# Grouped attention with its output projection inside the same loop, in 32-bit form and summed in PSUM

### What does this kernel compute?

```python
def attention(x, wq, wk, wv, wo):          # H, KV, HD = 16, 4, 128
    q = (x @ wq).reshape(b, s, H, HD)
    k = (x @ wk).reshape(b, s, KV, HD)
    v = (x @ wv).reshape(b, s, KV, HD)
    q = apply_rope(q, cos, sin)
    k = apply_rope(k, cos, sin)
    k = jnp.repeat(k, rep, axis=2)
    v = jnp.repeat(v, rep, axis=2)
    scores = jnp.einsum('bqhd,bkhd->bhqk', q, k) / np.sqrt(HD)
    scores = jnp.where(causal[None, None], scores, jnp.finfo(scores.dtype).min)
    probs = jax.nn.softmax(scores, axis=-1)
    out = jnp.einsum('bhqk,bkhd->bqhd', probs, v).reshape(b, s, H * HD)
    return out @ wo                        # wo: 2048 x 256
```

### What was edited?

`grouped_kv` now also loads all of `wq` and `wo`, 2 MB each, and splits the whole of `wq` once: the high half on ScalarE ahead of the values, the low half on GpSimd behind the keys. `grouped_attention` goes batch by batch and in a batch head by head, wholly unrolled, and reads `wq` and the values where they lie, with no transfers of its own. The output of a unit is saved as 32-bit numbers to a buffer of two and multiplied by that head's `wo` at once, one 32-bit matmul of 128 tokens x 256 columns for each tile; the sum over the heads of a batch stays in two PSUM banks, which are added to `u` after the batch's last head. Those two banks come out of the scores' four. In a step the products with the values now come last. `project_out` is no longer called here (another layer still uses it).

```diff
@@ grouped_kv
         def load(sp):
...
+            sp.dma_start(wq[:, :, :], wq_d.rearrange("(c p) n -> p c n", p=P)).then_inc(wq_in, 16)
+            sp.dma_start(mem.wo[:, :, :], wo_d.rearrange("(h p) n -> p h n", p=P)).then_inc(wo_in, 16)
...
         def _(act):
...
+            act.wait_ge(wq_in, 16)
+            for c in range(DC):
+                nc.scalar.activation(mem.wq_hi[:, c, :], wq[:, c, :], ACT.Identity).then_inc(wq_hi_ready, 1)
...
         def _(pool):
...
+            for c in range(DC):
+                pool.wait_ge(wq_hi_ready, c + 1)
+                nc.gpsimd.tensor_tensor(mem.wq_lo[:, c, :], wq[:, c, :], mem.wq_hi[:, c, :].bitcast(F32),
+                                        ALU.subtract).then_inc(wq_ready, 1)
+            pool.wait_ge(wq_ready, DC)
+            pool.wait_ge(wo_in, 16)
@@ grouped_attention
-    TILES = BATCH * TPB
-    SDEEP = 4
-    QB, AB, SB, TB = 0, 1, 2, 6
-    LAG, OUT = 3, 8
+    UNITS = BATCH * HEADS
+    TILES = UNITS * TPB
+    SDEEP, PDEEP, QDEEP = 2, 6, 2
+    QB, AB, SB, TB, OB = 0, 1, 2, 4, 6
+    LAG, PV, SAVED, OUT = 3, 8, 11, 13
...
-            def split(h):
-                dve.wait_ge(w_hi_ready, h + 1)
-                nc.vector.tensor_tensor(w_lo[:, :, :], raw, w_hi[:, :, :].bitcast(F32), ALU.subtract).then_inc(w_ready, 1)
...
+            def rotation(n):
+                m, i = n // TPB, n % TPB
+                if i >= 2:
+                    m, part = m + 2, i - 2
+                else:
+                    m, part = m + 1, i + 2
+                if 2 <= m < UNITS:
+                    rotate(m, part)
...
+            def collect(n):
+                m, i = n // TPB, n % TPB
+                if m % HEADS == HEADS - 1 and i % 2:
+                    dve.wait_ge(out_done, n + 1)
+                    t = TPB * (m // HEADS) + i - 1
+                    nc.vector.tensor_tensor(acc[:, t:t + 2, :], acc[:, t:t + 2, :],
+                                            ps[:, OB + i // 2, :].rearrange("p (t n) -> p t n", t=2),
+                                            ALU.add).then_inc(out_saved, 1)
...
+            steps((LAG + 1, save), (0, maximum), (1, shares), (0, rotation), (OUT + 1, collect))
...
+            def save_output(n):
+                m = n // TPB
+                if n % TPB == 0:
+                    act.wait_ge(a_done, n + TPB)
+                    if m >= 2:
+                        act.wait_ge(out_done, TPB * (m - 1))
+                    nc.scalar.activation(a[:, m % 2, :], ps[:, AB, :], ACT.Identity).then_inc(a_saved, 1)
+            steps((LAG, save), (0, exponent), (SAVED, save_output))
...
+            def score(n):
+                m, i = n // TPB, n % TPB
+                b, g, bank = m // HEADS, m % HEADS // REP, SB + n % SDEEP
+                if i == 0:
+                    pe.wait_ge(q_ready, m + 1)
+                if n >= SDEEP:
+                    pe.wait_ge(p_ready, n - SDEEP + 1)
...
+            def output(n):
+                m, i = n // TPB, n % TPB
+                h = m % HEADS
+                if i == 0:
+                    pe.wait_ge(a_saved, m + 1)
+                if h == 0 and m and i % 2 == 0:
+                    pe.wait_ge(out_saved, i // 2 + 1)
+                T.matmul(ps[:, OB + i // 2, (i % 2) * D:(i % 2 + 1) * D], a[:, m % 2, i * P:(i + 1) * P], mem.wo[:, h, :],
+                         start=h == 0 and i % 2 == 0, stop=h == HEADS - 1, skip_group_check=True).then_inc(out_done, 1)
+            for m in range(2):
+                project(m)
+            steps((0, score), (LAG, transpose), (0, projection), (OUT, output), (PV, products))
@@ grouped_attention_layer
-            grouped_attention(core, mem, wq_d)
-            project_out(core, mem.at, mem.wo, core.u)
+            grouped_kv(core, mem, norm1_d, wq_d, wk_d, wv_d, wo_d, rope_d)
+            grouped_attention(core, mem, core.u)
```

More of the change, by code:

```diff
@@ L695, in rope_product, with grouped_kv @@
     return nc.vector.tensor_tensor(crossed[H:P, :], src[0:H, :], sin[0:H, :], ALU.mult)
-def grouped_kv(core, mem, norm1_d, wk_d, wv_d, rope_d):
+def grouped_kv(core, mem, norm1_d, wq_d, wk_d, wv_d, wo_d, rope_d):
     nc, ps = core.nc, core.ps
@@ L705, in grouped_kv @@
         lo = [st.sb("wk_lo", [P, DC, KV * P], F32R), st.sb("wv_lo", [P, DC, KV * P], F32R)]
+        wq = st.sb("wq", [P, DC, wq_d.shape[1]])
         straight = st.sb("straight", [P, 2, SEQ])
         crossed = st.sb("crossed", [P, 2, SEQ])
+        wq_in, wo_in, wq_hi_ready, wq_ready = st.sem("wq_in"), st.sem("wo_in"), st.sem("wq_hi_ready"), st.sem("wq_ready")
         w_in = [st.sem("wk_in"), st.sem("wv_in")]
@@ L777, in _, with grouped_attention @@
                 last.then_inc(v_done, 1)
-def grouped_attention(core, mem, wq_d):
+def grouped_attention(core, mem, acc):
     nc, ps = core.nc, core.ps
-    HEADS = wq_d.shape[1] // P
+    HEADS = mem.wo.shape[1]
     REP = HEADS // mem.kt.shape[1]
-    TILES = BATCH * TPB
-    SDEEP = 4
-    QB, AB, SB, TB = 0, 1, 2, 6
-    LAG, OUT = 3, 8
-    with Stage(core) as st:
[L796 to L812, removed]
+    UNITS = BATCH * HEADS
[3 more added lines that the diff above has]
+    LAG, PV, SAVED, OUT = 3, 8, 11, 13
+    with Stage(core) as st:
+        qt = st.sb("qt", [P, QDEEP, SEQ])
+        straight = st.sb("straight", [P, 2, SEQ])
+        crossed = st.sb("crossed", [P, 2, SEQ])
+        prob = st.sb("prob", [P, PDEEP, SEQ])
+        pt_hi = st.sb("pt_hi", [P, 2, TPB, SEQ], F32R)
+        pt_lo = st.sb("pt_lo", [P, 2, TPB, SEQ], F32R)
+        a = st.sb("a", [P, 2, SEQ])
+        shift = st.sb("shift", [P, PDEEP, 1])
+        total = st.sb("total", [P, PDEEP, 1])
+        share = st.sb("share", [P, PDEEP, 1])
         q_done, q_turned, q_ready = st.sem("q_done"), st.sem("q_turned"), st.sem("q_ready")
@@ L817, in grouped_attention @@
         a_done, a_saved = st.sem("a_done"), st.sem("a_saved")
+        out_done, out_saved = st.sem("out_done"), st.sem("out_saved")
         block = st.block()
@@ L821, in keys, with steps @@
             return (n % TPB + 1) * P
[L823 to L836, removed]
+        def steps(*lags):
+            for n in range(TILES + OUT + TPB):
                 for back, step in lags:
@@ L838, in remaining @@
                     if 0 <= n - back < TILES:
[L839 to L881, removed]
@@ L883, in _, with norm @@
+                        step(n - back)
         @block.gpsimd
         def _(pool):
-            def norm(h, n):
-                pool.wait_ge(share_ready, TILES * h + n + 1)
-                d = n % SDEEP
+            def norm(n):
+                pool.wait_ge(share_ready, n + 1)
+                d = n % PDEEP
                 nc.gpsimd.tensor_tensor(prob[:, d, 0:keys(n)], prob[:, d, 0:keys(n)],
                                         share[:, d, :].to_broadcast([P, keys(n)]), ALU.mult).then_inc(p_normed, 1)
-            def head(h, left):
-                for n in range(TILES):
-                    norm(h, n)
@@ L896, in _ @@
-            heads(pool, head)
+            steps((0, norm))
         @block.vector
         def _(dve):
-            def rotate(h, b, part):
-                if part in (0, 3):
-                    settle(dve)
[L904 to L910, removed]
-                else:
[L912 to L915, removed]
@@ L917, in split @@
-            def split(h):
-                dve.wait_ge(w_hi_ready, h + 1)
-                nc.vector.tensor_tensor(w_lo[:, :, :], raw, w_hi[:, :, :].bitcast(F32), ALU.subtract).then_inc(w_ready, 1)
[L922 to L927, removed]
-                                        negate=True).then_inc(shift_ready, 1)
@@ L930, in shares, with rotate @@
[L930 to L940, removed]
+            def rotate(m, part):
+                if part == 0:
+                    dve.wait_ge(q_done, m + 1)
+                d = m % 2
+                if part < 3:
+                    last = rope_product(nc, part, straight[:, d, :], crossed[:, d, :], ps[:, QB, :],
+                                        mem.rope[:, 0, :], mem.rope[:, 1, :])
+                    if part == 2:
+                        last.then_inc(q_turned, 1)
+                else:
+                    settle(dve)
+                    if m >= QDEEP:
+                        dve.wait_ge(s_done, TPB * (m - QDEEP + 1))
+                    nc.vector.tensor_tensor(qt[:, m % QDEEP, :], straight[:, d, :], crossed[:, d, :], ALU.add).then_inc(q_ready, 1)
@@ new lines, in rotation, with maximum @@
+            def rotation(n):
+                m, i = n // TPB, n % TPB
+                if i >= 2:
+                    m, part = m + 2, i - 2
+                else:
+                    m, part = m + 1, i + 2
+                if 2 <= m < UNITS:
+                    rotate(m, part)
+            def maximum(n):
+                dve.wait_ge(s_done, n + 1)
+                if n >= PDEEP:
+                    dve.wait_ge(p_ready, n - PDEEP + 1)
```

(182 more changed lines are left out.)

### What did one profiled run look like?

The page is one execution under the profiler, slowest core; times in us unless marked ns, Lnnn a source line. Parts: engine busy times, 40 slices in busy tenths (PEclk is TensorE's granted clock), DMA queues, the critical chain, the costliest instruction groups (busy, mean ns, idle before and its releaser), DMA issues. The chain is left out here.

```text
span 2467.1 us, 42508 instructions
## 1 busy us (share of the span) xinstructions
PE 1983.7 (80%) x12013; PEld 1627.6 (66%) x12013; DVE 1533.8 (62%) x4152; ACT 1206.2 (49%) x3384; POOL 678.1 (27%) x943
## 2 busy tenths in 40 slices
PE   2689998598388679998789599999998648898976
PEld 1566666498277656666579478878886337777763
DVE  6688984412478578886521466556654447777873
ACT  1145554221178325555312277777773136776751
POOL 0133334132045123333223100000003104554531
PEclk6799999799599689999989799999999779999998
DMA  0000001597111000001199300000000011111101
GB/s 25 30 26 26 26 22 34 170 329 245 48 28 34 26 26 26 26 26 35 35 311 331 105 14 14 13 13 13 21 1 26 24 48 44 35 28 43 35 1 41
DMA packets 128250, 148.11 MB, mean 60 GB/s; under 512 B 15046, under 2 KB 91372, under 8 KB 128108
## 3 DMA queue, kind: packets, MB, share of 16 engines
q1 hardware_dynamic: 121516, 132.30, 17.4%
q0 software_dynamic: 4416, 12.06, 1.3%
q10 hardware_dynamic: 2176, 2.10, 0.3%
HBM read 108.93 MB, written 11.27 MB: 49 GB/s over the span
## 5 line engine op out<-in xcount | busy, mean ns | idle before, releaser
L1918 POOL TENSOR_TENSOR prob<-prob,share 128x256 f32<-128x256 f32 (+3 forms) x384 | 253.9, 666 | 281.0 <-DVE share L2053 276.2
L889 POOL TENSOR_TENSOR prob<-prob,share 128x128 f32<-128x128 f32 (+3 forms) x256 | 184.3, 720 | 356.2 <-DVE share L934 355.8
L2061 DVE TENSOR_TENSOR pt_lo<-ps,pt_hi 128x256 fp32r<-128x256 f32 (+3 forms) x384 | 173.9, 453 | 65.4 <-ACT pt_hi L1976 56.0
L1965 ACT ACTIVATE prob<-ps,shift 128x256 f32<-128x256 f32 (+3 forms) x384 | 192.0, 500 | 44.9 <-DVE shift L2046 38.3
L1976 ACT ACTIVATE pt_hi<-ps 128x256 fp32r<-128x256 f32 (+3 forms) x384 | 157.8, 411 | 97.9 <-PE ps L2140 95.4
L991 ACT ACTIVATE pt_hi<-ps 128x128 fp32r<-128x128 f32 (+3 forms) x256 | 112.6, 440 | 188.8 <-PE ps L1046 188.7
L2140 PE MATMUL ps<-ident,prob 128*128 128x128 f32 x864 | 164.5, 282 | 39.2 <-DVE pt_lo L2061 28.9
L2046 DVE TENSOR_REDUCE shift<-ps 128x1 f32<-128x256 f32 (+3 forms) x384 | 172.4, 449 | 32.1 <-PE ps L2130 31.8
L1035 PE MATMUL ps<-kt,qt 128*128 (+4 forms) x512 | 182.5, 439 | 0.0
L1584 PE MATMUL ps<-xt,up 128*128 128x128 f32 x1472 | 175.8, 279 | 0.0
L1584 PEld LDWEIGHTS ps<-xt,up 128*128 128x128 f32 x1472 | 172.3, 196 | 0.1
(11 more groups left out here) (445 smaller groups left out, 5660.3 us busy)
## 6 DMA issues: line engine op xcount, KB each, us to landing
up<-in_L_ffn_w SPq DMA_DIRECT2D x92, 512.0 KB, 6.5
dn<-in_L_ffn_w SPq DMA_DIRECT2D x46, 512.0 KB, 5.2
queries_in<-u SPq DMA_DIRECT2D x96, 128.0 KB, 2.3
keys_in<-u SPq DMA_DIRECT2D x80, 64.0 KB, 2.0
at<-in_L_ffn_wq SPq DMA_DIRECT2D x32, 128.0 KB, 2.3
vg_hi<-v_hi SPq DMA_DIRECT2D x16, 256.0 KB, 2.7
vg_lo<-v_lo SPq DMA_DIRECT2D x16, 256.0 KB, 2.9
given<-rows SPq DMA_DIRECT2D x4, 1024.0 KB
```

Of the source, the lines that this page charges most:

```text
L889: nc.gpsimd.tensor_tensor(prob[:, d, 0:keys(n)], prob[:, d, 0:keys(n)], share[:, d, :].to_broadcast([P, keys(n)]), ALU.mult).then_inc(p_no ...
L1918: nc.gpsimd.tensor_tensor(prob[:, d, 0:keys], prob[:, d, 0:keys], share[:, d, :].to_broadcast([P, keys]), ALU.mult).then_inc(p_normed, 1)
L1965: nc.scalar.activation(prob[:, n % PDEEP, 0:keys], ps[:, SB + n % SDEEP, 0:keys], ACT.Exp, bias=shift[:, n % SDEEP, :], accum_out=total[:, ...
L2061: V.tensor_tensor(pt_lo[here], ps[:, TB + n % 2, 0:keys].rearrange("p (k q) -> p k q", q=P), pt_hi[here].bitcast(F32), ALU.subtract).then_ ...
```

### How long did it take before?

| what | value |
| --- | --- |
| time, median of 3 (lowest to highest) | 2467.95 us (2463.68 to 2470.97) |
| the profiled execution's own time | 2468.83 us |
| its span in the profile | 2467.1 us |
| granted TensorE clock, mean over the span | 0.909 |
| PE busy in the span | 1983.7 us (80%) |
| DVE busy | 1533.8 us (62%) |
| ACT busy | 1206.2 us (49%) |
| POOL busy | 678.1 us (27%) |

### What did the forecast say?

The prediction took TensorE as the limit in the attention loop and mostly in the output stage after it. Output stages -111, loops +74, ends and earlier start +3 gave -34 us: 2434 us, 8 in 10 between 2402 and 2466.

### Did it help?

New time over old: 0.9941, so faster.

The changed kernel took 2453.99 us (median of 4; 2451.4 to 2456.2), the kernel before beside it 2469.46 us: a ratio of 0.9941, 95% interval 0.992 to 0.9963. It is faster by 15.5 us (0.6%), not by the 34 us forecast. The profiled execution has a span of 2454.4 us at a mean granted clock of 0.916.

A forecast was written before the change was run, and what follows sets the result against it.

The forecast's parts named there:

- what the removal is worth: After the attention loop: removing the separate output stage of about 55.5 us in each of two layers saves 111 us.
- the new tails: After each layer's loop: the new end (save, four matmuls, addition) adds about 3 us a layer.
- Starting each loop earlier: Before each layer's loop: having wq split at the start saves about 1.5 us.
- the split of `wq`: Before the loops: the splitting and the 4 MB of loads should hide behind keys and values.
- four 32-bit products of 0.44 us: In the attention loop: four 32-bit matmuls of 128 x 256, 0.44 us each, add 1.76 us of TensorE a unit.
- TensorE's wait for the saved output: At the start of each unit's products: a wait of 0.62 us on average, most of it expected to go.
- The loops: Both attention loops: a unit goes from 8.05 to about 9.2 us, 1.15 x 64 = 74 us more.
- the product term: In the attention loop: the four 32-bit output products add 1.76 us a unit, all on TensorE.
- two score banks instead of four: In the loop: TensorE waits for the exponential of two tiles before; at 0.8 us a unit, 2485 us; slower overall 0.10.

### Why the forecast had the direction right and the size wrong

**The main cause of the outcome.** The separate output stages went, 103 us in the two layers, and the loops started 5 us earlier in the two together, but the attention loops grew by 93 us, so little was left: 15 us. A unit of the loop (one head of one batch, 64 in all) went from 7.9 to 9.45 us. Of that, 0.8 us isn't the new product but a queue order: on ScalarE the change issues the saving of a unit's output behind the exponential of that step, where it had stood ahead. That exponential has to wait for a score that TensorE has only just made. TensorE's next products wait for the save, because the output has one PSUM bank. With the save alone put back ahead of the exponential the kernel took 2403.18 us instead of 2453.99, and a unit 8.66 us.

**Right: what the removal is worth.** The forecast took 111 us off for the two output stages and put 6 us back for the new tails; the edges in the traces give -103 us together. Starting each loop earlier was put at -3 us for both layers and was -4.7. The forecast had the split of `wq` hidden behind keys and values. The low half on GpSimd wasn't fully: it ended 2.5 us after the values were done. It cost nothing against the kernel before, which had waited there for a transfer of weights: TensorE stood idle there for 4.38 us, and for 4.83 us before.

**Right for one product, too high for the sum: four 32-bit products of 0.44 us.** Where two of them count, taking them out took 0.86 us off a unit, 0.43 us each. But what a product costs depends on its place. Leaving out those of a unit's third and fourth tile, which stand behind its last score, where TensorE waits in any case, changed nothing (2454.44 us, 9.44 us a unit); leaving out those of the first and second took the unit to 8.59 us and the time to 2398.66 us. For all units the forecast put 4 x 0.44 x 64 = 113 us; outside the wait for the save the loops grew by 87 us, 26 less. Part of that stands in every unit, 1.49 us more without the wait and not 1.76; the rest lies at the starts and ends of the loops. No run shows why the remaining work got shorter. The Trainium skill's page "FP8 and Floating Point Precision" (TensorE Precision Notes) says that true FP32 takes 4 passes through the array. The trace agrees in size: 0.43 us for 256 columns at a granted clock of 1.00, against 0.23 us for 512 columns in one pass of a three-matmul product, 3.7 times as much for each column.

**Wrong: the step that failed.** The forecast had TensorE's wait for the saved output, 0.6 us a unit and 38.4 us in all, mostly vanish, since the products now come last in their step on TensorE. It looked at the waiting engine's order only. The wait stayed, 0.69 us in a steady unit, and in the whole run it went from 37.2 to 43.6 us: this step was 38.4 + 6.4 = 45 us wrong. Behind it the stretch from a unit's last score to the next products grew from 0.90 and 1.12 us in two units to 2.17: maximum 0.69, exponential 0.69, save 0.59, and the steps between. Two output products sit inside that stretch, and so taking them out changed nothing.

**Luck.** The loops missed by 19 us (93 instead of 74) because the 45 us of the wait and the 26 us of the product term went opposite ways. With the save put first the wait did go as forecast, to 0.9 us in the whole run, and the kernel took 2403.18 us, 31 us less than the 2434 us forecast. That the measured time came within 20 us of the forecast is in part luck.

**The rival that was named, two score banks instead of four, didn't come true.** Over the whole run TensorE's matmuls waited 2.4 us for an exponential before a score. When the wait for the save was taken away it didn't come back there: the 2.4 us stayed as they were.

**What stays open.** With the save first, the unit is 8.66 us, and taking the products of the third and fourth tile out as well leaves it there. The timelines show a chain on VectorE from the last score to the next query projection, 2.86 us in both runs, with the projection starting 0.05 to 0.06 us after its end. That this chain sets the 8.66 us is read, not tested. Nor was a second bank for the output tried.

The Trainium skill's page "Perfetto Trace Analysis" (section Identifying Performance Opportunities, Optimization Strategy) says that a gap that repeats on the engine that should be saturated can mean that SBUF or PSUM has no room for the next tile. The gap here repeated in nearly every unit (60 times for 64), and the output does have one bank, but turning two instructions of ScalarE round closed it (43.6 to 0.9 us in the whole run) with the same banks.

### What carries over to other kernels?

When a wait is forecast to go, follow the instruction it waits for: where does that stand in its own engine's order, and what must finish ahead of it? Work that is moved into a loop costs only where it stands on the loop's longest round trip between engines, so find the point in the period where the bottleneck engine waits, and count what lies before it and after it separately. Here the save that frees a bank belonged ahead of the work that depends on the newest tile.

### What did the runs show of the hardware?

Little that was unexpected; the surprise was one of order. GpSimd took 9.08 us for two subtractions of 128 x 2048 32-bit numbers, 4.5 us each, so that the split of `wq` ended 2.5 us after the values.
